# A patch-embedding, long-convolution and expert-FFN block: the filter network moves from ahead of the projection into its first four half rows

## The diff under test

The filter's constants no longer hold back the first image chunk, and the projection's steps start without the filter. Each of the filter's matmuls now stands at the end of one of the first four half rows and writes into the free eighth slot of `acc`; VectorE takes it up (`filter_end`) between the first and the second part of writing the tokens out, after a wait for the whole half row, and does the range reduction in the first three steps of the half row that follows. ScalarE's sines and exponentials stand after the steps 10, 13 and 16. The split of the FFN weights, with the wait for their loading, moves from the rows 1 and 2 to the rows 2 and 3. The rows 0 and 1 become straight code on every compute engine, row 2 on TensorE and GpSimd too, and VectorE's loop over the rows 3 and 4 is cut in two.

```diff
+TWO_PI = split_two_pi()
+FILTER_STEPS = 2 + 2 * 6 + 2
...
-        SPLIT_ROWS = (1, 3)
+        SPLIT_ROWS = (2, 4)
+        FILTER_ROWS = 2
...
+        f_ps = acc[:, 7, 0:L]
...
+        SIN_AT, DECAY_AT = (KC + 4, 2 * KC + 4), 2 * KC + 1
...
         @block.sync
         def _(sp):
+            sp.dma_start(ident[:, :], ident_d).then_inc(proj_in, 16)
             for k in range(KC):
-                if k == 0:
-
-                    sp.wait_ge(consts_in, 16 * 7)
                 sp.dma_start(xr[:, k, :], x_chunks[:, k // 2, k % 2, :]).then_inc(chunk_in[k], 16)
                 if k == 0:
-                    sp.dma_start(ident[:, :], ident_d).then_inc(proj_in, 16)
                     sp.dma_start(wp_raw, wprojT.rearrange("(k p) e -> p k e", p=P)).then_inc(proj_in, 16)
                     sp.dma_start(bp[:, :], b_proj.partition_broadcast(P)).then_inc(proj_in, 16)
...
-            act.wait_ge(consts_in, 16 * 7)
-            for n in range(2):
-                act.wait_ge(f_dve, 7 * n + 8)
-                act.activation(hid, ang, ACT.Sin).then_inc(f_act, 1)
-            act.wait_ge(f_dve, 16)
-            for h in range(2):
-                act.activation(decay[:, h, :], t_s, ACT.Exp, scale=f3[:, 6 + h:7 + h]).then_inc(f_act, 1)
             act.wait_ge(proj_in, 16 * 3)
             act.activation(wp[:, 0, :, :], wp_raw, ACT.Copy, scale=WSCALE).then_inc(wsp_hi, 1)
 
...
+            def filter_part(q):
+
+                for n in range(2):
+                    if q == SIN_AT[n]:
+                        act.wait_ge(f_dve, 6 * n + 8)
+                        act.activation(hid, ang, ACT.Sin).then_inc(f_act, 1)
+                if q == DECAY_AT:
+                    for h in range(2):
+                        act.activation(decay[:, h, :], t_s, ACT.Exp, scale=f3[:, 6 + h:7 + h]).then_inc(f_act, 1)
+
...
+            order(0, 0, 0)
+            order(1, 0, 1)
             act.dma_start(w_raw[:, 0:W1F].rearrange("p (e h) -> p e h", e=E),
                           w1[:, 0:P, :].rearrange("e c h -> c e h")).then_inc(wraw_in, 16)
...
-            order(0, 0, 0)
-            order(1, 0, 1)
-            for n in range(2 * KC):
-                high_part(n, n)
-                order((n + 2) % (2 * KC), (n + 2) // (2 * KC), n + 2)
+            for q in range(2 * KC * FILTER_ROWS):
+                high_part(q % (2 * KC), q)
+                order((q + 2) % (2 * KC), (q + 2) // (2 * KC), q + 2)
+                filter_part(q)
             act.wait_ge(wraw_in, 64)
...
-            pe.wait_ge(consts_in, 16 * 7)
-            pe.matmul(tp[0][0:FO, 0:L], fw1_s, z_s, start=True, stop=True).then_inc(f_mm, 1)
-            pe.wait_ge(f_act, 1)
-            pe.matmul(tp[1][0:FO, 0:L], fw2_s, hid, start=True, stop=True).then_inc(f_mm, 1)
-            pe.wait_ge(f_act, 2)
-            for h in range(2):
-                pe.matmul(tp[0][0:96, 512 * h:512 * h + L], fw3_s[:, 96 * h:96 * h + 96], hid,
-                          start=True, stop=True).then_inc(f_mm, 1)
-            pe.wait_ge(f_dve, 18)
+            def filter_layer(q):
+
+                if q == KC - 1:
+                    pe.wait_ge(consts_in, 16 * 7)
+                    pe.matmul(f_ps[0:FO, :], fw1_s, z_s, start=False, stop=True, skip_group_check=True).then_inc(f_mm, 1)
+                elif q == 2 * KC - 1:
+                    pe.wait_ge(f_act, 1)
+                    pe.matmul(f_ps[0:FO, :], fw2_s, hid, start=False, stop=True, skip_group_check=True).then_inc(f_mm, 1)
+                elif q == 3 * KC - 1:
+                    pe.wait_ge(f_act, 4)
+                    pe.matmul(f_ps[0:96, :], fw3_s[:, 0:96], hid, start=False, stop=True,
+                              skip_group_check=True).then_inc(f_mm, 1)
+                elif q == 4 * KC - 1:
+                    pe.matmul(f_ps[0:96, :], fw3_s[:, 96:D], hid, start=False, stop=True,
+                              skip_group_check=True).then_inc(f_mm, 1)
+
             pe.wait_ge(proj_in, 16 * 3)
-            pe.wait_ge(wsp_lo, 1)
...
             def project(n, q, hn):
 
                 k, s = n % KC, n % 2
+                if isinstance(q, int) and q == 0:
+                    pe.wait_ge(wsp_lo, 1)
                 pe.wait_ge(low, q + 1)
                 for i in range(HALF):
                     for c, (i0, _) in enumerate(OUT):
                         if k == 0 and i == i0:
                             pe.wait_ge(half_out[c], hn)
+                    if k == 0 and i == HALF - 1 and isinstance(hn, int) and 1 <= hn <= 4:
+                        pe.wait_ge(f_taken, hn)
...
                     mm = pe.matmul(o, xl[:, s, t], wp[:, 0, k, :], start=False, stop=(k == KC - 1),
                                    skip_group_check=True)
+                    if i == HALF - 1 and isinstance(q, int):
+                        filter_layer(q)
                     if i + 1 in [i1 for _, i1 in OUT]:
                         mm.then_inc(half_acc, 1)
 
             turn(0, 0)
-            with pe.Fori(0, G - 1) as gy:
+            for q in range(2 * KC * FILTER_ROWS):
+                turn((q + 1) % (2 * KC), q + 1)
+                project(q % (2 * KC), q, q // KC)
+            for n in range(2 * KC):
+                q = 2 * KC * FILTER_ROWS + n
+                turn((n + 1) % (2 * KC), q + 1)
+                project(n, q, q // KC)
+            with pe.Fori(FILTER_ROWS + 1, G - 1) as gy:
                 for n in range(2 * KC):
...
-            for n in range(2):
-                dve.wait_ge(f_mm, n + 1)
-
-                f_step(dve.tensor_scalar(ang, tp[n][0:FO, 0:L], fc[:, n:n + 1], fc[:, 2:3], ALU.add, ALU.mult))
-                f_step(dve.tensor_scalar(nr, ang, 1 / (2 * math.pi), MAGIC, ALU.mult, ALU.add))
-                f_step(dve.tensor_scalar(nf, nr, MAGIC, None, ALU.subtract))
-                rest = 2 * math.pi
-                for bits in (7, 17, 30):
-                    part = round(rest * 2 ** bits) / 2 ** bits
-                    rest -= part
-                    f_step(dve.scalar_tensor_tensor(ang, nf, -part, ang, ALU.mult, ALU.add))
-                f_step(dve.tensor_scalar(ang, ang, 3.1415925, -3.1415925, ALU.min, ALU.max))
             f_step(dve.tensor_scalar(f3[:, 6:8], f3[:, 2:4], -1.0, None, ALU.mult))
-            for h in range(2):
+
+            def filter_angle(n, part):
+
+                if part == 0:
+                    dve.wait_ge(f_mm, n + 1)
+                    ins = dve.tensor_scalar(ang, f_ps[0:FO, :], fc[:, n:n + 1], fc[:, 2:3], ALU.add, ALU.mult)
+                    ins.then_inc(f_taken, 1)
+                    dve.wait_ge(f_taken, n + 1)
+                elif part == 1:
+                    f_step(dve.tensor_scalar(nr, ang, 1 / (2 * math.pi), MAGIC, ALU.mult, ALU.add))
+                    f_step(dve.tensor_scalar(nf, nr, MAGIC, None, ALU.subtract))
+                elif part == 2:
+                    f_step(dve.scalar_tensor_tensor(ang, nf, -TWO_PI[0], ang, ALU.mult, ALU.add))
+                    f_step(dve.scalar_tensor_tensor(ang, nf, -TWO_PI[1], ang, ALU.mult, ALU.add))
+                elif part == 3:
+                    f_step(dve.scalar_tensor_tensor(ang, nf, -TWO_PI[2], ang, ALU.mult, ALU.add))
+                    f_step(dve.tensor_scalar(ang, ang, 3.1415925, -3.1415925, ALU.min, ALU.max))
+
+            def filter_taps(h):
                 dve.wait_ge(f_mm, 3 + h)
-                dve.wait_ge(f_act, 3 + h)
-                dve.scalar_tensor_tensor(kp[:, h, P - 1:PADDED], tp[0][0:96, 512 * h:512 * h + L], f3[:, h:h + 1],
-                                         decay[:, h, :], ALU.add, ALU.mult).then_inc(f_dve, 1)
-                nd[0] += 1
-            dve.wait_ge(f_dve, nd[0])
-            f_step(dve.tensor_scalar(kp[:, :, P - 1:PADDED], kp[:, :, P - 1:PADDED], 1.0 / (2 * L), None, ALU.mult))
-
-            f_step(dve.tensor_tensor(kp[:, :, P - 1], kp[:, :, P - 1], f3[:, 4:6], ALU.add))
+                dve.wait_ge(f_act, 4)
+                dve.scalar_tensor_tensor(kp[:, h, P - 1:PADDED], f_ps[0:96, :], f3[:, h:h + 1],
+                                         decay[:, h, :], ALU.add, ALU.mult).then_inc(f_taken, 1)
+                dve.wait_ge(f_taken, 3 + h)
+
+            def filter_end(hn):
+
+                if hn < 2:
+                    filter_angle(hn, 0)
+                else:
+                    filter_taps(hn - 2)
+                if hn == 3:
+                    f_step(dve.tensor_scalar(kp[:, :, P - 1:PADDED], kp[:, :, P - 1:PADDED], 1.0 / (2 * L), None,
+                                             ALU.mult))
+                    f_step(dve.tensor_tensor(kp[:, :, P - 1], kp[:, :, P - 1], f3[:, 4:6], ALU.add))
+
...
@@ -389,17 +438,23 @@
                     low_part(half * KC + k, q0 + k)
                     if not first:
                         statistics(hn - 1, SHARE[k - 1], SHARE[k])
+                    if isinstance(hn, int) and 1 <= hn <= 2 and k <= 3:
+                        filter_angle(hn - 1, k)
                 tokens_out(hn, 1 + HALF * hn, (0,))
```

(52 more changed lines are left out.)

## What the kernel has to compute

```python
# x: 128 images, 3 x 224 x 224; 16 x 16 patches give 196 tokens of 768 numbers; embedding 192
def _L0_tok_ref(x, W_proj, b_proj):                  # stage a: the projection
    patches = patchify(x)
    return jnp.einsum('bnd,ed->bne', patches, W_proj) + b_proj
...
def _implicit_filter(L, w1, b1, w2, b2, w3, b3, freq, deltas_abs):   # stage a: the filter network
    z, t = _pos_emb(L)
    h = jnp.sin(freq * (z @ w1.T + b1))
    h = jnp.sin(freq * (h @ w2.T + b2))
    h = h @ w3.T + b3
    if MODULATE:
        decay = jnp.exp(-t[:, None] * deltas_abs[None, :])
        h = h * (decay + SHIFT)
    return h
...
h = _L0_tok_ref(x, L0_tok_W_proj, L0_tok_b_proj)
h = jnp.concatenate([jnp.broadcast_to(cls_tok, (h.shape[0], 1, h.shape[2])), h], axis=1)
h = h + _L0_attn_ref(_layernorm(h, axis=-1), ...)    # stage b: causal convolution with the filter over 197 tokens
h = h + _L0_ffn_ref(_layernorm(h, axis=-1), ...)     # stage c: each token through the best of 4 experts (192 -> 768 -> 192)
```

## Baseline

| | |
|---|---|
| median of 3 runs | 1610.08 us (1609.28 to 1610.25) |
| profiled execution: its own time | 1608.8 us |
| profiled execution: its span | 1607.0 us |
| TensorE busy | 1399.0 us, 87% |
| VectorE busy | 1120.1 us, 70% |
| ScalarE busy | 850.9 us, 53% |
| GpSimd busy | 758.6 us, 47% |

### Profiler output for the unedited kernel

How to read it: one execution, slowest core, us unless ns; L and a number is a source line. 1 busy time by engine, 2 the same in 40 slices (tenths; PEclk the granted TensorE clock), 3 DMA queues, 4 the chain that set the end, 5 groups by cost and what they waited for, 6 DMA issues and landing times.

```text
span 1607.0 us, 48057 instructions
## 1 busy us (share of the span) xinstructions
PE 1399.0 (87%) x14109; PEld 1302.8 (81%) x14110; DVE 1120.1 (70%) x2115; ACT 850.9 (53%) x1583; POOL 758.6 (47%) x888
## 2 busy tenths in 40 slices
PE   5899999999969996537549888888999999999997
PEld 5899999999969996425438877777889899898987
DVE  3687777777775566897747665655677777777775
ACT  4575555555533331637536555555556566565664
POOL 1111222222225541327768888888655555455454
PEclk9999999999989998556769999999999999999999
DMA  8557464464314444002242222222211111111121
GB/s 278 216 204 293 141 228 179 140 228 180 137 42 131 131 129 143 3 13 78 79 148 87 90 88 90 87 90 83 74 59 52 56 56 57 57 52 59 48 64 32
DMA packets 80265, 176.81 MB, mean 110 GB/s; under 512 B 11994, under 2 KB 61080, under 8 KB 79582
## 3 DMA queue, kind: packets, MB, share of 16 engines
q1 hardware_dynamic: 55218, 124.38, 23.5%
q0 software_dynamic: 20224, 40.72, 7.2%
q10 hardware_dynamic: 4780, 11.20, 2.1%
HBM read 130.06 MB, written 47.47 MB: 110 GB/s over the span
## 4 chain that ended last, share of the span: by engine, by line
PE 28%; POOL 11%; issue 10%; DMA 5%; DVE 4%; ACT 1%; POOLq 1%; DVEq 1%; ACTq 0%
PE cps L1106 14%; PE cps L1121 12%; POOL rows L756 7%; DMA out<-H 5%; POOL out L1192 2%; DVE bn L807 2%; POOL H L1183 1%; PE cps L1096 1%; PE cps L1097 1%; DVEq L807 1%; POOL H L1182 0%; DVE hTl L863 0%; ACT H L1010 0%; DVE H L954 0%; POOLq L745 0%
## 5 line engine op out<-in xcount | busy, mean ns | idle before, releaser
L1106 PE MATMUL cps<-H,w1s 128*128 128x256 f16 x3150 | 450.0, 274 | 9.1 <-ACT H L1024 4.7
L1121 PE MATMUL cps<-w2s,H 128*128 x3780 | 418.8, 247 | 41.2 <-DVE H L945 30.6
L1024 ACT ACTIVATE H<-cps,b1s 128x256 f32<-128x256 f32 x630 | 297.9, 473 | 274.0 <-PE cps L1106 246.2
L1121 PEld LDWEIGHTS cps<-w2s,H 128*128 128x128 f16 x3780 | 325.5, 98 | 75.0 <-issue 58.1
L1106 PEld LDWEIGHTS cps<-H,w1s 128*128 x3150 | 300.0, 98 | 40.0 <-issue 14.9
L274 PE MATMUL acc<-wp,xh 128*128 128x192 f16 x1176 | 291.5, 248 | 9.9 <-DVE xl L356 9.8
L276 PE MATMUL acc<-wp,xh 128*128 128x192 f16 x1176 | 291.0, 247 | 0.0
L277 PE MATMUL acc<-wp,xl 128*128 128x192 f16 x1176 | 291.0, 247 | 0.0
L1192 POOL DMA_INDIRECT out<-H x210 | 224.8, 1070 | 140.0 <-issue 139.4
L952 DVE CAST H<-H 128x512 f16<-128x512 f32 x315 | 146.7, 466 | 160.1 <-ACT H L1024 155.2
L424 POOL COPY H<-xr 128x384 f32<-128x384 f32 x168 | 85.5, 509 | 363.6 <-PE tp L261 348.1
(11 more groups left out here) (152 smaller groups left out, 2062.9 us busy)
## 6 DMA issues: line engine op xcount, KB each, us to landing
xr<-x SPq DMA_DIRECT2D x84, 896.0 KB, 4.6
H<-rows SPq DMA_DIRECT2D x105, 196.0 KB
skew<-kpad SPq DMA_DIRECT2D x48, 394.0 KB, 3.4
wsplit<-H ACTq DMA_DIRECT2D x1, 5376.0 KB, 14.9
out<-H POOLq DMA_INDIRECT x210
rows<-H,dest POOLq DMA_INDIRECT x197, 2.4
w1s<-wsplit SPq DMA_DIRECT2D x2, 1536.0 KB, 9.5
H<-w ACTq DMA_DIRECT2D x1, 2304.0 KB, 42.5
```

Of the source, the lines that this page charges most:

```text
L1024: act.activation(gel[:, b, :], ps[:, bank, 0:TS], ACT.Gelu, bias=b1s[:, bass.ds(NB * ex + b, 1)], scale=1 / WSCALE).then_inc(gel_done, 1)
L1106: mm = pe.matmul(o, w1s[:, h, bass.ds(ex * HID + part * W1F + b * P, P)], mov, start=(n == 0), stop=(n == 4))
L1121: mm = pe.matmul(o, g[:, s, b, t], w2s[:, h, bass.ds(ex * (NB * D) + b * D, D)], start=(b == 0 and j == 0 and n == 0), stop=(b == NB - 1 a ...
```

## Forecast, written ahead of the run

TensorE was taken to bound stage a's projection once it runs. From 1610 us, 16 us went for the earlier start and the stall and 7 us were added for the filter's new place: 1601 us, range 1596 to 1607.5.

## On the chip

Change in run time: -0.61%.

The kernel after takes 1601.12 us (median of 5 runs, 1599.56 to 1601.36), beside 1610.25 us for the kernel before in the same comparison (5 runs, 1609.28 to 1612.94): ratio 0.9939, 95% interval 0.9924 to 0.9953. It is faster by 9.1 us.

What follows compares the result with a forecast made beforehand.

Steps and rivals of the forecast that it cites:

- The stall, 8 us: Before row 1, ScalarE's idling for FFN weights and TensorE's slower clock would go with the split a row later: 8 us gained.
- The earlier start, 8 us: At the kernel's start, the projection's first transpose would come at about 12 us in place of 19.78 us: 8 us gained.
- The filter at its new place, 7 us: In stage a, half-row ends, table loads, range reductions and waits for chunks would add 7 us.
- The half-row ends: At four half-row ends, a small matmul and VectorE's take-up ahead of writing out tokens: some 0.7 us each, 3 us.
- The table loads: On ScalarE, three loads of 1.28 us would exceed its pause by about 0.6 us each: 2 us added.
- Range reductions and waits for chunks: VectorE's range reductions and its waits for image chunks that come due earlier would add 2 us.
- The other side: Saturated transfers leave 2 us of the start's gain, half-row ends and table loads cost 12 us: 1612 us; slower given 0.04.

Runs made afterwards that it cites:

- the split put back: The kernel after with the FFN weight split and the wait for the weights back in rows 1 and 2: 1607.79 us, ratio 0.9987.
- the start cleared: The kernel after with the FFN weights issued after step 1's part of ScalarE's loop and VectorE's two small waits behind its first low part: 1597.22 us.

## Review

### Why the prediction was right, and where its terms were off

The forecast was 1601 us (1596 to 1607.5): 8 us for an earlier start, 8 us for a stall on the FFN weights that would go, less 7 us for the filter at its new place. Measured were 1601.12 us beside 1610.25 us. **The main cause of the gain is the weight split a row later.** With that alone, and the old start and the old filter, the kernel took 1598.84 us beside 1609.79 us (ratio 0.9932, 0.9917 to 0.9947), which cannot be told from the whole change (0.9939, 0.9924 to 0.9953). With everything but that, it took 1607.79 us (ratio 0.9987, 0.9977 to 0.9996), and the stall was as long as before (6.77 beside 6.60 us). In the whole change the early start and the filter in the half rows all but cancel: at step 49 of the projection's 168 steps, after all of the filter's work, the whole change leads the kernel before by 11.30 us and the split moved alone by 11.28 us. Whether the early start and the filter's new place add anything to the later split is not shown: by the medians the split alone is 2.3 us faster than the whole change, in the traced executions its stage a ends 1.6 us later.

- **The stall, 8 us: right, and for the reason given.** Before row 1 ScalarE waited for the weights, and step 12 came 8.04 us after step 11 in place of 2.5 us; TensorE then ran at a lower granted clock for some microseconds (0.92 as a mean from 60 to 100 us). With the split moved alone step 12 came after 2.49 us, the clock from 60 to 100 us was 1.00, and the lead over the kernel before grew by 7.77 us from step 2 to step 14. Not forecast: up to step 28 the steps that carry split pieces lost about 2 us less in their later place. That is measured, but not explained.
- **The earlier start, 8 us: mis-sized, 5.7 us.** The first transpose was put at 12 us and started at 11.80 us, so the transfers and the missing filter chain were judged rightly. The step that failed is the silent one, that the projection follows its first transpose as before. It came 6.5 us behind it, before only 4.0 us (19.78 and 23.79 us), because in their programs' order ScalarE first issues four transfers of weights (to 15.11 us) and VectorE first waits for two small transfers (to 16.46 us) that now run beside the image chunks: the class token's took 12.2 us from issue to landing, 3.0 us before. With the issuing and the waits moved together out of the way the kernel took 1597.22 us, the first projection matmul started at 15.95 us in place of 18.25 us, and the lead at the end of the first row was 3.4 us larger. The Trainium skill ("DMA: Bandwidth & Descriptors", section "Issuing engines are not separate DMA queues") says that transfers issued by different engines run on the same DMA engines and interleave; the traces agree, 3.0 us and 12.2 us for the same 96 KB.
- **The filter at its new place, 7 us: mis-sized, 5.2 us.** Without the filter network (1596.80 us) the steps of the rows 0 and 1 took 2.5 us each from step 2 on, and the difference to the whole change adds up to 5.2 us. The half-row ends were put at 3 us and cost 4.26 us: each delays the writing out of the last patches, and the fourth, with the scaling of the filter, costs 1.67 us. The table loads were put at 2 us and cost 0.30 us: the sum took what exceeds ScalarE's pause in one step as lost, but the following step came after 2.07 us in place of 2.5 us and gave it back. Range reductions and waits for chunks were put at 2 us; the reductions cost 0.63 us, and from step 2 on chunks were not waited for. The Trainium skill ("ScalarE: Activation LUTs", section "What ACT_TABLE_LOAD costs") counts a drain of about 1.38 us beside a load of about 1.28 us, 2.66 us for every switch. The trace has the load (1.28 us) and no drain: ScalarE's copy ends at 45.32 us, the load runs from 45.34 us and the sine starts at 46.64 us. By the page's figure three switches would take some 4 us more of ScalarE (an estimate, three times 1.38 us); the measurement decides.

So the sum by the steps of stage a is 5.7 us for the start, 7.8 us for the stall and 2 us for the split's later place, less 5.2 us for the filter: 10.3 us, where the trace has 10.2 us at step 51. The gain of the start was put 2.3 us too high, the cost of the filter 1.8 us too high, and 2 us of gain were not forecast at all; these offset each other, and stages b and c took 1.1 us more in the traced execution. That the total came out so close to 1601 us is luck.

The other side, in which full transfers would turn the start's gain into waits for image chunks, did not happen: even when the projection started 2.3 us earlier still, its steps from 5 to the end of the half row took 2.5 us each. What came late beside the image chunks were small transfers that had been off the path, the filter's constants and the class token.

### What to carry to other kernels

When a chain is taken from the head of a kernel, follow the next result to its first use on every engine, in program order: instructions that were hidden behind the chain (issuing four transfers, two waits for small constants) are then the start. A wait for data that is long in coming is best moved behind the work that needs no such data; here that one move gave as much as the whole change. The earlier start without it brought the weights 4.0 us sooner, but the wait for them stayed as long (6.77 beside 6.60 us), since the work ahead of the wait was done sooner too. Work put into an engine's pause of a periodic step costs only what the following steps cannot give back, and work put ahead of the results that the next step needs costs in full.

### What the runs showed of the hardware

At the end of the weight split TensorE stands still once, and almost the same pause was followed by two different clocks. First the kernel after, then the kernel before with the split moved alone: the first matmul behind the pause, with the idle time before it in brackets, and windows of one microsecond (TensorE busy is the first number behind the comma, the granted clock the third from the end):

```profile
149.27 0.25 PE L300 MATMUL acc<-wp,xh 128*128 128x192 f16 x1 [1.96 <-DVE xl L405]
```

```profile
150.00:151.00 1.00, 1.00 (x15) 0.88 (x13) 1.00 (x2) 0.00 (x0) 0.00 (x0) 1.00 1.60 688
151.00:152.00 1.00, 1.00 (x12) 0.99 (x11) 0.96 (x4) 0.00 (x0) 0.00 (x0) 1.00 0.00 0
```

```profile
149.29 0.25 PE L274 MATMUL acc<-wp,xh 128*128 128x192 f16 x1 [1.95 <-DVE xl L356]
```

```profile
150.00:151.00 1.00, 1.00 (x11) 0.85 (x9) 1.00 (x2) 0.00 (x0) 0.00 (x0) 0.68 1.60 688
151.00:152.00 1.00, 1.00 (x9) 0.96 (x7) 0.97 (x4) 0.00 (x0) 0.00 (x0) 0.50 0.00 0
```

And the same place in the kernel before, where the split ends a row earlier:

```profile
129.31 0.25 PE L274 MATMUL acc<-wp,xh 128*128 128x192 f16 x1 [2.10 <-DVE xl L356]
```

After 1.96 us without work the clock stayed at 1.00 (2.4 GHz), after 1.95 us it fell to 0.50 (1.2 GHz), and the steps 50 and 51 took 1.65 us longer. In the kernel before it stayed at 1.00 even after 2.10 us. It fell at this place in the traces of all four experiments (the split moved alone, the split put back, the start cleared, no filter), after pauses of 1.95 to 1.97 us, and in neither that of the kernel before nor that of the kernel after. This is why the split moved alone, level at step 49, ends stage a 1.6 us behind the whole change in these traces, and why the cleared start keeps 1.8 us of its 3.4. These runs do not show it to be a property of any of the kernels: each trace is a single execution, and none was repeated. The Trainium skill ("TensorE: Matmul & The Clock Gate", section "What's actually happening") says that the monitor behind the clock runs free and does not start anew with the kernel, and that the number of slow matmuls at a kernel's start therefore varies from run to run. Whether the same lies behind the two outcomes here, no run shows.
